# Moving one subtraction of the start-up from GpSimd to VectorE in a fused long-convolution and routed-FFN kernel

**Profile.** How to read it: one execution, slowest core, us unless ns; L and a number is a source line. 1 busy time by engine, 2 the same in 40 slices (tenths; PEclk the granted TensorE clock), 3 DMA queues, 4 the chain that set the end, 5 groups by cost and what they waited for, 6 DMA issues and landing times.

```text
span 893.9 us, 15771 instructions
## 1 busy us (share of the span) xinstructions
PE 880.0 (98%) x4478; PEld 781.4 (87%) x4478; DVE 753.9 (84%) x2596; ACT 376.0 (42%) x642; POOL 7.4 (1%) x23
## 2 busy tenths in 40 slices
PE   5999999999999999999999999999999999999998
PEld 3667999998889998889998889999889999889997
DVE  8989998988898888889888889888889888888722
ACT  5763553454443344443344444344444334442100
POOL 3000000000000000000000000000000000000000
PEclk9999999999999999999999999999999999999999
DMA  7621315443333543433444344444333444333331
GB/s 234 243 58 47 77 32 143 140 119 117 115 111 102 141 117 117 117 116 106 130 117 122 115 119 112 119 117 132 112 117 109 117 117 138 111 115 113 94 95 48
DMA packets 74759, 103.32 MB, mean 116 GB/s; under 512 B 23972, under 2 KB 56804, under 8 KB 74740
## 3 DMA queue, kind: packets, MB, share of 16 engines
q1 hardware_dynamic: 74212, 102.63, 40.0%
q0 software_dynamic: 160, 0.10, 0.2%
q10 hardware_dynamic: 368, 0.36, 0.1%
HBM read 67.34 MB, written 34.93 MB: 114 GB/s over the span
## 4 chain that ended last, share of the span: by engine, by line
PE 94%; DVE 4%; ACT 1%; DMA 1%; POOL 0%; issue 0%; ACTq 0%; POOLq 0%; DVEq 0%
PE out_ps L1428 26%; PE h_ps L1428 19%; PE out_ps L1432 13%; PE h_ps L1432 9%; PE turn_ps L1428 8%; PE turn_ps L1432 4%; PE conv_ps L1384 2%; PE conv_ps L1385 2%; PE conv_ps L1386 2%; PE conv_ps L1357 1%; PE conv_ps L1394 1%; PE conv_ps L1358 1%; PE conv_ps L1395 1%; PE conv_ps L1396 1%; PE conv_ps L1359 1%; PE h_ps L1437 1%
## 5 line engine op out<-in xcount | busy, mean ns | idle before, releaser
L1428 PE MATMUL out_ps<-b_lo,g_hi 128*128 128x512 f32 x496 | 196.2, 395 | 0.0
L1428 PE MATMUL out_ps<-b_hi,g_hi 128*128 128x512 f32 x496 | 194.7, 393 | 0.2 <-ACT g_hi L586 0.2
L1428 PE MATMUL h_ps<-a_hi,y_hi 128*128 128x384 f32 x480 | 161.4, 336 | 0.0
L1428 PE MATMUL h_ps<-a_lo,y_hi 128*128 128x384 f32 x480 | 161.4, 336 | 0.0
L1432 PE MATMUL out_ps<-b_hi,g_lo 128*128 128x512 f32 x496 | 122.6, 389 | 0.0
L1428 PEld LDWEIGHTS out_ps<-b_lo,g_hi 128*128 128x128 f32 x496 | 93.2, 188 | 21.2
L1428 PEld LDWEIGHTS out_ps<-b_hi,g_hi 128*128 128x128 f32 x496 | 93.0, 188 | 20.3 <-ACT g_hi L586 0.8
L1432 PEld LDWEIGHTS out_ps<-b_hi,g_lo 128*128 128x128 f32 x496 | 93.0, 188 | 20.0
L859 DVE SCALAR_TENSOR_TENSOR z<-swapped,step_other,part 128x64 f32<-128x64 f32 x384 | 92.3, 282 | 11.9
L852 DVE SCALAR_TENSOR_TENSOR part<-z,step_own,conv_ps 128x64 f32<-128x64 f32 x384 | 90.5, 277 | 8.7 <-ACT z L488 0.4
L1432 PE MATMUL h_ps<-a_hi,y_lo 128*128 128x384 f32 x480 | 93.1, 336 | 0.0
(11 more groups left out here) (244 smaller groups left out, 1483.4 us busy)
## 6 DMA issues: line engine op xcount, KB each, us to landing
xt_in<-in_xt SPq DMA_DIRECT2D x32, 512.0 KB, 3.3
x_in<-in_x SPq DMA_DIRECT2D x62, 256.0 KB, 3.6
out<-x_in SPq DMA_DIRECT2D x62, 256.0 KB, 3.1
moved<-square_sb SPq DMA_DIRECT2D x28, 512.0 KB, 2.7
square_sb<-moved SPq DMA_DIRECT2D x112, 128.0 KB, 2.9
b_in<-in_b_t SPq DMA_DIRECT2D x8, 512.0 KB, 6.9
a_in<-in_a_t SPq DMA_DIRECT2D x8, 512.0 KB, 9.1
moved_in<-square_in SPq DMA_DIRECT2D x26, 128.0 KB, 2.8
```

The lines of the kernel that those rows point to most:

```text
L1428: pe.matmul(o, hi[:, c, :], moving[:, c, columns], start=first and c == order[0] and moving is w_hi, stop=False)
```

**Timings so far.**

- time, median of 3: 895.44 us (895.26 to 895.78)
- the profiled execution's own time: 895.71 us
- its span: 893.9 us
- TensorE busy: 880.0 us, 98% of the span
- VectorE busy: 753.9 us, 84%
- ScalarE busy: 376.0 us, 42%
- GpSimd busy: 7.4 us, 1%, 23 instructions
- chain that ended last: TensorE 94%, VectorE 4%, ScalarE 1%, DMA 1%
- TensorE's granted clock: nine tenths or more in all 40 slices

**Reference program.**

```python
# cond: x is (64, 64, 1024), one kernel of length 1024 for each of 64 heads
dt = jnp.exp(log_dt)
A = -jnp.exp(log_A_real) + 1j * A_imag
dtA = A * dt[:, None]
P = dtA[:, :, None] * jnp.arange(L, dtype=jnp.float32)
Cs = Cc * (jnp.exp(dtA) - 1.0) / A
kernel = 2.0 * jnp.einsum('hn,hnl->hl', Cs, jnp.exp(P)).real
y = irfft(rfft(u * mask, n=2*L) * rfft(kernel, n=2*L))[..., :L]
y = (y + u * mask * D[:, None]) * mask
# ffn on every row of y: 64 experts of rank 16, top 16 by the router
scores = xf @ Wr.T
gates = softmax(top_k(scores, 16)); G = scatter of the gates
h = jnp.einsum('nd,krd->nkr', xf, A)
out = jnp.einsum('nkr,kdr->nd', h * G[:, :, None], B) * 2.0
return x + out
```

**Change tried.** GpSimd no longer subtracts the rounded turns from the turns. VectorE does it instead, behind `first_kernel()`, after waiting for GpSimd's rounding (`s_away_turn` at 3), and signals `s_far` to ScalarE as GpSimd did. GpSimd goes from its rounding straight to the wait for `s_kdone` and its four transfers.

```diff
@@ gpsimd
             pool.wait_ge(s_away_turn, 2)
             pool.tensor_scalar(far_sin[:, :, :], far_turn[:, :, :], ROUND, ROUND, ALU.add, ALU.subtract).then_inc(s_away_turn, 1)
-            pool.wait_ge(s_away_turn, 3)
-            pool.tensor_tensor(out=far_turn[:, :, :], in0=far_turn[:, :, :], in1=far_sin[:, :, :], op=ALU.subtract).then_inc(s_far, 1)
             pool.wait_ge(s_kdone, 1)
             for i in range(HT):
                 for block, source in first_rows(i, range(JM // 2, JM)):
@@ vector
                 dve.wait_ge(s_skips, 2)
                 dve.tensor_tensor(out=k_sb[:, :, PAD:PAD + P], in0=k_ps, in1=first_skips, op=ALU.add).then_inc(s_kdone, 1)
+
+            def turn_far():
+
+                dve.wait_ge(s_away_turn, 3)
+                dve.tensor_tensor(out=far_turn[:, :, :], in0=far_turn[:, :, :], in1=far_sin[:, :, :], op=ALU.subtract).then_inc(s_far, 1)
 
             def make_steps():
 
@@
             out_factors(0)
             first_kernel()
+            turn_far()
 
             dve.wait_ge(s_len, 16)
```

**Forecast.** The prediction took the start-up to be bound by a chain of waits through VectorE, GpSimd, its transfers and TensorE. 895.44 - 0.9 = 894.5 us; it predicted 894.6 us, range 893.9 to 895.6.

**Outcome.** Run time stayed within half a per cent, down by 0.12%.

| | before | after |
|---|---|---|
| time, median of 22 runs each | 895.43 us (894.57 to 896.01) | 894.40 us (894.00 to 894.98) |
| ratio to before, 95% interval | | 0.9988 (0.9983 to 0.9994) |
| the profiled execution's span | 893.9 us | 892.5 us |
| GpSimd busy | 7.4 us | 6.5 us |

The change gains 1.03 us; by the interval it is between 0.5 and 1.5 us. The time lies inside the predicted range and 0.2 us from the predicted 894.6 us.

The account below looks back on a forecast made before the run.

Parts of the forecast that it names:

- 1.01 us leave GpSimd: Start-up, GpSimd's queue: without its 1.01 us subtraction, its four issues should begin near 17.0 instead of 18.01.
- VectorE pays about 0.3 us: Start-up, VectorE: its added subtraction, about 0.3 us, fits in the 0.69 us that it waited for the sines.
- GpSimd's last transfer lands at about 21.1: Block transfers: GpSimd's last lands 2.60 us after issue, near 21.1; SyncE's untouched half, at 21.1 to 21.4, sets second head's products.
- VectorE caps the gain: Before first masking at 22.70: VectorE idled only 0.81 us, states gain 0.1 to 0.2 us; masking moves to about 21.8.
- Nothing behind absorbs or multiplies the shift: Behind the start-up: TensorE and VectorE nearly gapless, TensorE busy 690.00 of 690.00 us from 150 to 840 us.
- The way to a slower kernel: Eight transfers issued together: last takes 2 us longer, kernel 896.4 us, still within 0.2%; slower by over 0.2% had chance 0.03.

**Why the prediction was right, and where one step missed.**

The main cause: GpSimd's four transfers of the first tile's Toeplitz block start earlier, because nothing stands in GpSimd's queue between its rounding and its wait for the kernel row. The issues began at 17.08 instead of 17.96 us, TensorE's products for the second head at 21.07 instead of 22.25, VectorE's masking of the first chunk at 21.57 instead of 22.70, and the kernel went from 895.43 to 894.40 us, ratio 0.9988 (0.9983 to 0.9994).

It was shown by putting an idle subtraction, whose result nobody reads, back into GpSimd's queue with VectorE still doing the real one. The issues went back to 18.01 and the masking to 22.93, VectorE idled 0.86 us for TensorE, TensorE for the transfers, and the time was 895.67 us beside 895.76 us for the old kernel. The interval of that ratio, 0.9987 to 1.0005, is wide, so it is the trace that carries the argument. With four such subtractions the issues began at 19.52 and the kernel took 901.50 us, so a later start of the transfers does cost time.

The earlier sines have a small part at most. With the real subtraction merely later on VectorE and the transfers early, `step_own`, the first thing that VectorE makes out of the sines, came at 18.17 instead of 17.91 and the time stayed at 894.45 us. In the old kernel it came at 18.39; that last 0.22 us was not tested. By the traces the sines can account for no more than the earlier start of the states that VectorE hands from chunk to chunk, which is 0.13 us beyond the 0.09 us by which the whole run was ahead.

Point by point:

- *1.01 us leave GpSimd, so the issues begin near 17.0.* Right: 17.08. They now wait 0.24 us for VectorE's kernel row.
- *VectorE pays about 0.3 us, in time that it would have waited.* Right: 0.29 us. The Trainium skill, "VectorE: DVE Perf Modes", section "The TRN2 errata — SBUF-src ops pay a fixed extra latency per instruction", gives (N+151)/0.96 ns for an fp32 tensor_tensor; at N = 128 that is an estimate of 291 ns, and the trace agrees with its 0.29 us.
- *GpSimd's last transfer lands at about 21.1, SyncE's half at 21.1 to 21.4, and SyncE's half sets the second head's products.* This step missed. GpSimd's last transfer was given the 2.60 us of the old kernel; it took 2.0 us and landed near 20.7. In the old kernel it was issued at 19.51, just behind SyncE's first 512 KB weight load at 19.45; in the new one at 18.63, ahead of that load at 19.36. Other kernels bear this out: issued at 19.56 behind a load at 19.51 it took 2.8 us, and issued at 19.30 ahead of a load at 19.39 it took 2.1 us. SyncE's last landed at 20.9. SyncE's half did become the later one, but for the first head: it landed at nearly 20.0, GpSimd's at 19.7, and TensorE started at 20.02 after a wait of 0.16 us. The second head followed at 21.07 directly behind, set by TensorE's own order.
- *VectorE caps the gain: 0.81 us of idleness plus 0.1 to 0.2 us from an earlier start of the states.* The mechanism held: the idleness ahead of the first masking went from 0.81 us to nothing, and the chain of waits runs through VectorE there. The states started at 19.07 instead of 19.29, behind the products that feed them, which end at 17.00 + 1.77 = 18.77. Masking came at 21.57, where 21.8 was forecast. Of the 1.13 us, 0.81 are the idleness, 0.13 the states and 0.09 the early start of the profiled run; the other 0.1 us is that masking begins while VectorE's step before it still runs (21.18 + 0.48 = 21.66).
- *Nothing behind absorbs or multiplies the shift.* Right for the forecast: the products at the end of the start-up began 1.07 us earlier (50.91 to 49.84), and the timed runs differ by 1.03 us. The two profiled spans differ by 1.4 us; the 0.3 us more arise behind the start-up and are within the spread of single runs (894.57 to 896.01 us for the old kernel).
- *The way to a slower kernel: eight transfers issued together delay one another.* It did not happen: SyncE's four land in 2.2 to 2.5 us in both kernels, and GpSimd's last became shorter.

Why was the forecast gain of 0.9 us near? Because VectorE's cap was forecast by itself and held. That the missed landings did no harm is in part luck: they came earlier than forecast, and the second head's products were ready for VectorE about 0.2 us before it could mask. How narrow that margin is shows where one idle subtraction of 0.50 us moved the issues by 0.67 us: masking moved by 0.38 us, and the time was 894.60 us.

Two things could have spoiled it and are seen only in the runs. Leaving the subtraction on GpSimd but behind its issues also starts the transfers early (17.34), but took 896.21 us, ratio to the old kernel 1.0009 (1.0000 to 1.0018): VectorE then waited 2.39 us for the sines. And later transfers do not cost one for one: with the issues 2.44 us later than in the changed kernel, the time was 7.1 us more, because the transfers landed in 3.8 to 5.3 us beside the weight loads and TensorE's granted clock fell to 0.50 near the end of 4.94 us of idleness. With those loads held back until the transfers had landed, the landings were 2.0 to 2.1 us and the time 898.44 us, in a single run.

**What to carry to other kernels.**

When an engine both computes and issues transfers, look at what stands in its queue ahead of the issue and whether that work is needed so early. Then take as the gain the smaller of the transfers' shift and what every other engine that meets at the next step can make up: its idle time and what its own work moves forward. Look at each set of transfers that the next step waits for; here SyncE's half, which nobody touched, became the later one for the first head.

Moving the work to another engine differs from moving it behind the issues: here the first gained 1.0 us and the second lost about 0.8 us (between 0 and 1.6 by its interval), as the sines wait for it. A small transfer that is on the critical path should be issued ahead of the big loads of the same stretch.

**What the runs showed of the hardware.**

- GpSimd's 128x128 fp32 subtraction took 1.01 us while VectorE made its mask out of two inputs (0.69 us), 0.94 us for an idle subtraction of two tiles in the same place, and 0.47 us with VectorE idle. So half of the 1.01 us that the change removed was contention. It works the other way too: VectorE's subtraction took 0.29 us, and 0.54 us beside GpSimd's; its mask took 0.69 us, and 0.94 us where GpSimd ran one idle subtraction after another. In those, both inputs were the same tile, and the first took 0.50 us beside VectorE's subtraction (0.29 us) and a cast, so which engine pays differs from case to case. The Trainium skill, "GPSIMD Engine Reference", section "1. Specifications", says that GpSimd shares its SBUF interfaces with VectorE and contends with VectorE instructions that have two SBUF inputs; the trace agrees, with these numbers.
- A 16 KB transfer out of SBUF, issued by GpSimd, landed in 2.0 to 2.1 us where no weight load had been issued in the two microseconds before it, in 2.6 and 2.8 us where one had been issued 0.05 to 0.06 us before, and in 3.8 to 5.3 us where 512 KB weight loads moved up to 424 GB/s.
- TensorE's granted clock fell to 0.50 in two runs. In one, TensorE had been without a matmul for 4.94 us; the clock fell at about 24.5, shortly before the next matmul, and was at 1.00 again from 31.4. In the other, the gap was 2.44 us; the clock was still 1.00 when the matmuls began again at 22.43, fell at about 23.1 and was back at 1.00 from 26.6. In the kernel before, gaps of 0.77 and 0.32 us left it at 1.00.
